# Shared and expert blocks in a new order: two column steps at a time, conv by conv

### What does this kernel compute?

```python
h = afno(group_norm(x)) + x                 # a spectral filter; residual = h
feats = gelu(c1(group_norm(h), fe_w, fe_b)) # c1: a 64x64 matrix on the channels of every pixel
shared = 0
for s in range(2):
    shared = shared + gelu(c1(feats, shared_w[s], shared_b[s])) / 2
# a small net on the mean of feats scores 16 experts; the top 4 get softmax weights gate_w
out = shared
for e in range(16):
    out = out + gelu(c1(feats, expert_w[e], expert_b[e])) * gate_w[:, e][:, None, None, None]
return out + residual
```

### What does the change do?

The order of the blocks within an image is now a list, ORDER. It takes steps 0 and 1 together, then 2 and 3, 4 and 5, 6 and 7, and 8 alone, and alternates between the two steps of a pair, convolution by convolution; shared blocks still come before all expert blocks. An add waits for the last earlier add of the same step in place of the add just before it. Stores wait for the step's own last block. The units of the next image start, as before, five blocks after their step's last block, and never two behind one block.

```diff
+def together(convs):
+
+    return [(n, k) for steps in ((0, 1), (2, 3), (4, 5), (6, 7), (8,)) for k in range(convs) for n in steps]
+
+
+ORDER = together(SHARED) + together(TOPK)
+
+
+def last_block(n):
+
+    return SBLOCKS + ORDER[SBLOCKS:].index((n, TOPK - 1))
+
+
 def block_before(b, u):
 
-    n = needs(u)
     if b == 0:
-        return max(n - 3, -1)
-    return (b - 1) * BLOCKS + SBLOCKS + TOPK * (n + 1) - 1 + LOAD_LAG + u - units_of(n)[0]
+        return max(needs(u) - 3, -1)
+    earliest = (b - 1) * BLOCKS + last_block(needs(u)) + LOAD_LAG
+    return earliest if u == 0 else max(earliest, block_before(b, u - 1) + 1)
+
+
+def add_before(m):
+
+    b, i, n, _ = kind(m)
+    return b * BLOCKS + max((j + 1 for j in range(i) if ORDER[j][0] == n), default=0)
...
 def kind(m):
 
     b, i = divmod(m, BLOCKS)
-    n, k = divmod(i, SHARED) if i < SBLOCKS else divmod(i - SBLOCKS, TOPK)
-    return b, i, n, k
+    return b, i, *ORDER[i]
...
             def store(b, n):
 
-                sp.wait_ge(s_add, OPEN + b * BLOCKS + SBLOCKS + (n + 1) * TOPK)
+                sp.wait_ge(s_add, OPEN + b * BLOCKS + last_block(n) + 1)
...
                 dve.wait_ge(s_gelu, OPEN + 2 * m + 2)
-                dve.wait_ge(s_add, OPEN + m)
+                dve.wait_ge(s_add, OPEN + add_before(m))
```

### Where does the old version spend its time?

One profiled execution on the slowest core, in us unless ns is written; L12 is line 12 of the kernel. 1 busy time (PEld: TensorE's weight loads), 2 busy tenths in 40 slices (PEclk: granted clock), 3 DMA queues, 4 the chain that ended last, 5 costly groups with the idle time before them and its releaser, 6 DMA issues.

```text
span 1883.8 us, 40018 instructions
## 1 busy us (share of the span) xinstructions
PE 1627.0 (86%) x15184; PEld 645.8 (34%) x15184; DVE 1622.7 (86%) x3181; ACT 1308.1 (69%) x1479; POOL 406.8 (22%) x311
## 2 busy tenths in 40 slices
PE   5899889888968789989988998998998999899886
PEld 2444444444433223323322332332333234233211
DVE  5778776877634799999999999999999999999998
ACT  2344344434425688878888887888888888888886
POOL 2010011011102223223312322331332232233100
PEclk8999999999989999999999999999999999999998
DMA  9977887798496077447736736763772775477134
GB/s 217 210 197 170 213 216 186 165 218 210 93 209 159 18 164 181 113 104 175 180 71 163 168 89 142 174 158 71 174 168 68 173 177 118 101 176 176 25 90 112
DMA packets 165081, 282.40 MB, mean 150 GB/s; under 512 B 21464, under 2 KB 120064, under 8 KB 162864
## 3 DMA queue, kind: packets, MB, share of 16 engines
q1 hardware_dynamic: 157568, 256.01, 59.7%
q0 software_dynamic: 7344, 24.20, 4.6%
HBM read 179.51 MB, written 100.66 MB: 149 GB/s over the span
## 4 chain that ended last, share of the span: by engine, by line
DVE 27%; PE 23%; DMA 20%; issue 19%; ACT 6%; SPq 3%; POOL 2%; POOLq 0%; DVEq 0%; ACTq 0%; PEldq 0%
DVE big_h L930 23%; DMA big_h<-x 9%; DMA out<-big_h 7%; PE ps L421 5%; PE ps L579 5%; ACT y_buf L690 5%; PE ps L521 5%; DMA g_scratch<-g_all 4%; PE ps L431 2%; SPq L340 2%; DVE big_h L912 2%; PE ps L543 1%; PE ps L554 1%; PE ps L478 1%; POOL gt L759 1%
## 5 line engine op out<-in xcount | busy, mean ns | idle before, releaser
L930 DVE SCALAR_TENSOR_TENSOR big_h<-y_buf,gate,big_h 128x2048 f32<-128x2048 f32 x288 | 689.5, 2394 | 17.4 <-DVE big_h L930 0.5
L690 ACT ACTIVATE y_buf<-ps,w_sel 128x1024 f32<-128x1024 f32 x576 | 613.9, 1111 | 69.9 <-DVE big_h L930 52.1
L579 PE MATMUL ps<-big_f,w_sel 64*64 64x512 f32 x4608 | 588.8, 605 | 61.2 <-ACT y_buf L690 55.2
L751 POOL COPY g_row<-g_all 128x256 f32<-128x256 f32 x192 | 293.6, 1531 | 694.2 <-PE ps L543 566.4
L579 PE MATMUL ps<-big_f,w_sh 64*64 64x512 f32 x2304 | 310.4, 632 | 58.0 <-ACT y_buf L690 56.5
L690 ACT ACTIVATE y_buf<-ps,w_cols 128x1024 f32<-128x1024 f32 x288 | 309.8, 1112 | 71.1 <-DVE big_h L930 45.5
L930 DVE SCALAR_TENSOR_TENSOR big_h<-y_buf,big_h 128x2048 f32<-128x2048 f32 x144 | 331.1, 2299 | 12.9 <-ACT y_buf L690 7.1
L797 DVE CUSTOM_DVE_ANT_0 big_h<-big_h 96x192 f32<-96x192 f32 x1024 | 290.1, 350 | 30.2 <-DMA big_h<-x 25.2
L579 PEld LDWEIGHTS ps<-big_f,w_sel 64*64 64x64 f32 x4608 | 151.2, 132 | 458.5 <-ACT y_buf L690 325.1
L912 DVE SCALAR_TENSOR_TENSOR big_h<-big_h,gt,ps 128x768 f32<-128x768 f32 x192 | 193.4, 1007 | 50.8 <-PE ps L543 38.9
L681 ACT ACTIVATE big_f<-ps,gt 128x1024 f32<-128x1024 f32 x144 | 160.6, 1115 | 78.9 <-PE ps L554 78.3
(11 more groups left out here) (151 smaller groups left out, 782.4 us busy)
## 6 DMA issues: line engine op xcount, KB each, us to landing
big_h<-x SPq DMA_DIRECT2D x224, 576.0 KB, 7.4
out<-big_h SPq DMA_DIRECT2D x144, 512.0 KB, 5.3
g_all<-g_scratch SPq DMA_DIRECT2D x32, 768.0 KB, 11.6
g_scratch<-g_all POOLq DMA_DIRECT2D x56, 384.0 KB, 9.3
big_h<-x SPq DMA_DIRECT2D x48, 384.0 KB, 5.2
g_scratch<-big_h SPq DMA_DIRECT2D x8, 384.0 KB, 5.9
w_sel<-p_experts SPq DMA_DIRECT2D x32, 32.5 KB, 1.8
y_buf<-k_ws POOLq DMA_DIRECT2D x1, 512.0 KB, 8.0
```

Source lines behind the costliest of these rows:

```text
L579: i = mm(ps[to, 2 * c + q, :], w[rows, :], big_f[rows, v * PAIR + p * BANK:v * PAIR + (p + 1) * BANK], start=True, stop=True)
L690: a(y_buf[m % YBUFS][:, :, c, :], ps[:, 2 * c:2 * c + 2, :], ACT.Gelu, bias=bias).then_inc(s_gelu, 1)
L751: nc.gpsimd.tensor_copy(g_row[:, u % 2], g_y[:, :, u * UROW:(u + 1) * UROW]).then_inc(s_grow, 1)
L930: stt(hv, y_buf[m % YBUFS].rearrange("p q j n -> p q (j n)"), 0.5 if i < SBLOCKS else gate[:, k:k + 1], hv, MUL, ADD)\
```

### How long did it take before?

| | |
|---|---|
| time, median of 3 runs | 1883.92 us (1882.69 to 1888.28) |
| the profiled execution | 1885.65 us, span 1883.8 us |
| TensorE busy | 1627.0 us (86%) |
| VectorE busy | 1622.7 us (86%) |
| ScalarE busy | 1308.1 us (69%) |
| L930, VectorE, expert adds | 288 x 2394 ns = 689.5 us |
| L930, VectorE, shared adds | 144 x 2299 ns = 331.1 us |
| L912, VectorE, units of the next image | 192 x 1007 ns = 193.4 us |
| VectorE busy in 1350 to 1500 us | 143.74 of 150 us |

### What happened to the run time?

Run time went up by 1.9%.

The changed kernel takes 1919.28 us (1917.14 to 1923.21, 4 runs) against 1883.83 us: ratio 1.0189, 95% interval 1.0167 to 1.0211. It is 35 us slower. The profiled execution has a span of 1918.5 us, 34.7 us more than before.

A forecast was written before the change was run, and what follows sets the result against it. VectorE, busy 143.74 of 150 us, was taken to set the pace. From 1884 us, overlapping adds remove 46 and waits for loads add 70, about 24 us slower: 1908 us, range 1866 to 1942.

The forecast's parts named there:

- The cost, 70 us predicted: New waiting of VectorE for late loads: 6 to 16 us per image, 40 to 110 us in seven images, likeliest 70.
- the second load 13.9 us after the first store: SyncE's queue, steps 0 and 1: second store 7.6 us after the first, its load at 13.9 us, landing about 21.6 us.
- a wait of at least 3 us at step 1: VectorE wants step 1's first unit at about 18.3 us, its load lands at about 21.6 us: at least 3 us waiting.
- the other pairs waiting little by the queue alone: Pairs of steps after the first in an image: their loads are wanted within about 1 us of landing.
- The size of the sharing, 1.5 us a pair: First load of a pair shares the DMA engines with the second store: an estimated further 1.5 us per pair.
- The counter-case: Store and load overlap freely, only each image's first pair waits, 3 us: about 1859 us; faster by over 0.3% had 0.25.
- The gain, 46 us predicted: Neighbouring adds on VectorE overlap: some 26 per image save 0.15 to 0.3 us each, about 5.5 us, last image about 8.
- a limit of 2.35 us a block: Adds with no units between: the loop of convolution and gelu needs 21.12 us for nine blocks, 2.35 us each.

### Why was the prediction right, and where a term was off?

The prediction was 1908 us, slower, in a range of 1866 to 1942; measured were 1919.28 us against 1883.83.

**The main cause.** Taking two steps (pieces of 1,024 columns) together lets both end one block apart. SyncE stores a step, waits for that store, loads the next image into its place, and only then turns to the second step. In one image, the second step's load was therefore issued 15.2 us after the first store, and VectorE could work on its columns at 23.3 us, though it was ready for them at 19.4 us. VectorE, which sets the pace, takes its operations in order, and so it stood: for loads 77.0 us in seven images, against 11.5 us before. With the same new order and only the units of the next image (the operations of VectorE that need the loaded columns) taken up to three blocks later, those waits fell to 19.8 us and the kernel took 1850.19 us, 1.9% faster than the kernel before; the same shift in the old order gave only 0.8%. That settles that the late loads, and not the order of the blocks as such, made the change slower.

**The cost, 70 us predicted.** The new waiting was 74.4 us: 65.5 us more for loads, and 8.9 us for TensorE, for which the prediction had no term. So that the total came so close to 70 us is in part luck. The prediction had the second load 13.9 us after the first store and a wait of at least 3 us at step 1; it was 15.2 us and 3.83 us. It had the other pairs waiting little by the queue alone and more by sharing the DMA engines; the same image has waits of 1.87 and 2.38 us there. A store behind the other step's load took 7.05 and 9.15 us until its own load was issued, against 6.34 us for a store that followed no load. The size of the sharing, 1.5 us a pair, was a guess that no row then showed. With both stores of a pair issued first, the DMA engines were 92% busy at 233 GB/s over one pair, the late load moved from the second step to the first, 62.3 us of waits for loads were left, and the kernel took 1904.41 us. So queue order and DMA throughput both stand behind the late loads. The counter-case, that stores and loads overlap freely, so that only the first pair waits and the time comes out at 1859 us, fell with that: the first units of step 1 make up 28.2 us of the 77.0 us and those of step 0 another 7.6 us; the rest came behind them.

The Trainium skill, page "DMA: Bandwidth & Descriptors", section "Anatomy of one DMA — SWDGE (gpsimd) path" under "Where the ~2 µs actually goes", says that DMA engines do not wait on semaphores and that any such wait happens on the issuing sequencer before dispatch. This trace agrees: the second step's store was ready one add later than the first, about 2.4 us, and was issued 8.15 us after it, once SyncE had got past the first step's load.

**The gain, 46 us predicted.** This term was too large. By subtraction the rest of VectorE's path became 29 us shorter in seven images (4.1 us each, predicted 5.5), and the last image became 6.8 us shorter (predicted 8): 36 us. The prediction took some 26 adds in an image as gaining 0.15 to 0.3 us each. The adds in a row that were measured went from 2.50 to 2.37 us, a gain of 0.13 us, and the adds of step 8, which has no partner, still follow an add on their own columns: three of them in a row took 7.45 us, as three adds in a row did before (7.44 us). The prediction also held the loop of convolution and gelu to a limit of 2.35 us a block; the last image's 36 adds went at (82.63 - 2.35) / 35 = 2.29 us, so that was no firm limit.

**Gain and cost hang together.** The prediction worked out its first wait with blocks at the new pace (seven at 2.35 us and two units make its 18.3 us), so its sum does not count the overlap twice. But the 46 us are not what the overlap is worth by itself. With the wait for the add just before put back, the changed kernel took 1940.02 us, 0.8% or about 15 us more by the ratios; where the units were later, putting it back cost 2.0%. In the first case the slower VectorE waited 11.2 us less for loads and TensorE: a faster VectorE reaches the late loads sooner and gives part of its gain back there.

### What carries over to other kernels?

When an engine paces a kernel and also waits, in program order, for a transfer whose start another of its instructions releases, grouping work makes the releases come in bunches: work out when the last transfer of the bunch lands, and move the consumer by that much in the same edit. Here the overlap of the adds was worth 2.0% with the consumer moved and 0.8% without, and the new order with the consumer moved was 1.2% faster than the old order with the same move. Issuing both stores of a pair ahead of its loads recovered only 0.9%; over one pair the DMA engines were then 92% busy.

### What was not expected of the hardware?

**A wait costs an add even when it depends on nothing.** In the last image of the changed kernel, neighbouring adds work on different columns (step 8 apart) and each waits for the last add on its own columns; the image took 118.5 us. With that wait moved to the add just before, and nothing else changed, it took 125.3 us. The Trainium skill, page "VectorE: DVE Perf Modes", section "The DRAIN you can't avoid", reports eight copies as equally long with a semaphore after each and after the last alone. For these adds of 2,048 columns the measurement differs: 2.47 us from start to start with the wait put back ((1924.29 - 1847.81) / 31) and 2.29 us without, and the measurement decides.

**VectorE's stall slowed TensorE too.** After the unit that had waited 3.83 us for its load, the next unit did not wait and the one after it waited 1.91 us for TensorE. Four stretches before, during and behind the stall (start and end; length; busy us of TensorE, its weight loads, VectorE, ScalarE and GpSimd, each with its count; granted TensorE clock; DMA busy share; GB/s):

```profile
1526.00:1533.00 7.00, 5.76 (x72) 2.87 (x72) 5.96 (x4) 4.66 (x7) 3.29 (x2) 1.00 0.64 162
1533.00:1536.90 3.90, 0.29 (x4) 0.00 (x0) 1.11 (x2) 1.85 (x2) 0.00 (x0) 0.82 0.39 80
1536.90:1542.40 5.50, 5.45 (x36) 2.58 (x40) 5.35 (x3) 1.63 (x3) 0.97 (x1) 0.51 0.39 83
1542.40:1546.00 3.60, 3.60 (x48) 1.75 (x44) 1.84 (x2) 3.21 (x5) 0.63 (x1) 1.00 0.63 166
```

TensorE had been nearly idle (0.29 us busy in 3.90), waiting for that unit. Its granted clock then was 0.51, which is the 1.2 GHz level, for 5.50 us, and it came back to 1.00 after that. The unit that waited 1.91 us, at 1544.16, lies behind that slow stretch. Such waits for TensorE, none in the seven images before, came to 8.9 us after. The Trainium skill, page "TensorE: Matmul & The Clock Gate", section "Part 1: The HAM clock gate", describes such a fall of the clock after idleness; this trace agrees, with the 0.51 above. No run kept the clock up with the waits in place, so what the clock alone costs stays open.
